# Local attention of the third phase in two passes: maxima first, key-major products after

## The chip, the cores and the metric

The kernel runs on the 8 cores of one Trainium2 chip as one program. Each core works on its own 2 sequences of 512 tokens with 256 features. The time is the device time in microseconds of the slowest core; lower is better. TensorE is called PE, VectorE DVE, ScalarE ACT, GpSimd POOL and SyncE SP, as in the profile.

## The reference

Four layers follow each other on x (16 sequences, 512 tokens, 256 features): a segment attention, a mixture of experts, a local attention beside a linear recurrence with its own MLP, and a second mixture of experts. The change lies in the third:

```python
h = _layernorm(x, ln1_g, ln1_b)
q, k, v = heads(h @ WQ + bQ), heads(h @ WK + bK), heads(h @ WV + bV)   # H = 16, DH = 16
scores = jnp.einsum('bhqd,bhkd->bhqk', q, k) / jnp.sqrt(jnp.float32(DH))
diff = i[:, None] - i[None, :]
allowed = (diff >= 0) & (diff < WIN)                                   # WIN = 128
scores = jnp.where(allowed, scores, -jnp.inf)
attn = jax.nn.softmax(scores, axis=-1)
ao = jnp.einsum('bhqk,bhkd->bhqd', attn, v)
attn_out = ao @ WO + bO
ssm_out = states(h @ Bw, A) @ Cw
x1 = x + g * attn_out + (1.0 - g) * ssm_out                            # g = sigmoid(h @ Wg + bg)
return x1 + gelu(_layernorm(x1, ln2_g, ln2_b) @ W1 + b1) @ W2 + b2
```

## The kernel before

A core holds its activations in SBUF through four phases, whose buffers carry the prefixes a_, b_, c_ and d_. The changed one, `attn1_phase`, is c_. It runs once for each of the two sequences (`it` 0 and 1), with T = 4 tiles of 128 tokens. The end of one sequence's body already issues the first work of the next.

The order of the work is written out by hand: each engine has a `body(it)` with a loop over steps n, in which an `if` places every helper; the engines meet by semaphores alone. An engine runs its instructions in that order, so whatever stands behind a waiting instruction waits too.

Two heads of 16 features lie beside each other, and q and k are first spread: `spread_qk` (L2252, eight times, PAIRS1 = 8) multiplies them by 0/1 matrices, so that each head occupies 64 rows, four groups of 16. The groups hold the four combinations of the rounded part and the remainder of q and k; one product over 64 rows in fp32r thus gives the sum of all. `q4_copy` (ACT) and `k4_copy` (DVE, L2018) take the results out of PSUM.

Then come NS = 32 steps per sequence, step n for query tile i = n//8 and pair of heads j = n%8. A query tile needs its own key tile and the one before it, hence 256 keys (128 for i = 0, called narrow below). A step is:

- PE `scores`: the mask as a product of an identity with the window in bf16 (L2284), and on it two products with 64 rows (L2288), queries in partitions and keys in columns.
- DVE `maxima` (L2039): one reduction over both heads, negated.
- ACT `exp` (L1848): two exponentials with the maximum as bias, each with its sum accumulated.
- DVE `inverse_sums` (L2047); then the probabilities are multiplied by the inverse, on DVE in the 8 steps of NORMALISED_ON_DVE and on POOL in the other 24 (L1694).
- PE `transposes` (L2305), LAG_T = 3 steps later: four of 128x128, so that keys lie in partitions; ACT `pT_copy` (L1860) takes them out.
- PE `values` (L2324), LAG_P = 5 steps later: four products 128x32 into the output of a tile, feature-major, 32 rows for a head of which 16 are zero.

When a query tile is complete, ACT `ao_hi` (L1872) and DVE `ao_lo` (L2059) split its 512 columns into a rounded part and a remainder, PE `state_output` (L2334) adds the recurrence's share and `attention_output` multiplies by wo, whose rows are padded to 32 for a head, OC = 4 chunks and twelve products. DVE or POOL mix the two with the gates (L2119 and on). DVE also does the next phase's or sequence's norms between the steps (L1949, L2071 scales the gates).

## Time and profile before

| | us |
|---|---|
| median of 3 runs | 784.19 (784.12 to 786.13) |
| profiled execution, its own time | 787.16 |
| its span, slowest core (core 4) | 785.1 |
| PE busy | 647.4 (82%) |
| DVE busy | 486.3 (62%) |
| ACT busy | 355.3 (45%) |
| POOL busy | 252.1 (32%) |

The page is of the slowest core. A timeline row gives the start, the duration, the engine, the line, the operation, output and inputs, partitions and columns, and how many instructions the row joins. A duration reaches from the start to the modelled end and overlaps the next one, so what an operation costs in a full queue is the distance from its start to the next start. In square brackets stands how long the engine was idle before it, and who released it. A row of the table by stage has the stretch, its length, the busy us of PE, PE's weight loads, DVE, ACT and POOL with their instruction counts in brackets, then PE's granted clock (1.00 is 2.4 GHz, 0.50 is 1.2), the share of DMA and GB/s. The stretch 440.90 to 528.40 is the attention block of sequence 0 from the first spread product to the last values, 572.00 to 644.20 is the block of sequence 1.

### The profile page before, as it was taken

How to read it: one execution, taken by the hardware profiler on the slowest of the kernel's cores; microseconds unless marked ns; L12 is line 12 of the kernel's file. 1: busy time of each engine (PE TensorE's matmuls, PEld its weight loads, DVE VectorE, ACT ScalarE, POOL GpSimd, SP SyncE). 2: the span in 40 equal slices, each digit the busy share in tenths (PEclk: the TensorE clock that was granted, in tenths of full speed). 3: DMA queues.
4: the chain of work that ended last, by engine and by line, in shares of the span. 5: the costliest groups of instructions: out<-in, count | busy, mean ns of one | idle time of the engine just before them, and what ended most of it. 6: DMA issues, size and time to landing. Idle time of an engine off the chain costs nothing. (4 is left out here: it accounts for less than half of the span.)

```text
span 785.1 us, 19603 instructions; the slowest of 8 cores (762.6 to 785.1 us)
## 1 busy us (share of the span) xinstructions
PE 647.4 (82%) x8220; PEld 517.2 (66%) x8220; DVE 486.3 (62%) x1066; ACT 355.3 (45%) x763; POOL 252.1 (32%) x275
## 2 busy tenths in 40 slices
PE   4467679898887867898965899998989996788896
PEld 3356568777776766677754645666865665767685
DVE  3296776667676555788885653567266554346866
ACT  3526553445452313353441465662478762443521
POOL 1176223422422003241356063544227641032200
PEclk9769878899999977999995965999999997969999
DMA  8812211112111004700000000000000040000000
GB/s 195 257 30 56 51 35 30 30 30 69 31 43 30 12 9 115 305 0 1 1 0 1 0 1 1 1 1 1 1 2 1 2 167 1 0 1 1 0 28 28
DMA packets 11287, 30.77 MB, mean 39 GB/s; under 512 B 1856, under 2 KB 6720, under 8 KB 10304
## 3 DMA queue, kind: packets, MB, share of 16 engines
q1 hardware_dynamic: 11200, 29.53, 13.3%
q8 instruction: 65, 1.06, 0.6%
q14 instruction: 22, 0.18, 0.1%
HBM read 19.03 MB, written 2.10 MB: 27 GB/s over the span
## 5 line engine op out<-in xcount | busy, mean ns | idle before, releaser
L1694 POOL TENSOR_TENSOR c_prob<-c_prob,c_inv 128x512 f32<-128x512 f32 (+1 forms) x48 | 45.3, 946 | 94.5 <-DVE c_inv L2047 94.3
L2039 DVE TENSOR_REDUCE c_nmax<-c_s_ps 128x2 f32<-128x512 f32 (+1 forms) x64 | 39.8, 621 | 57.7 <-PE c_s_ps L2288 57.6
L1848 ACT ACTIVATE c_prob<-c_s_ps,c_nmax 128x256 f32<-128x256 f32 (+1 forms) x128 | 56.2, 445 | 39.5 <-DVE c_nmax L2039 39.1
L986 POOL TENSOR_TENSOR a_swap<-a_swap,a_consts 128x512 f32<-128x512 f32 x16 | 25.4, 1588 | 112.0 <-DMA a_swap<-a_raw 112.0
L76 PE MATMUL a_w_ps<-a_xT_hi,a_wqk_hi 128*128 128x256 f32 x128 | 44.0, 344 | 8.3 <-ACT a_raw L1040 4.4
L1373 PE MATMUL a_w_ps<-a_mem,a_sT 64*32 64x65 f32 x1856 | 26.9, 237 | 19.9 <-ACT a_mem L1065 16.8
L2305 PE MATMUL c_t_ps<-c_consts,c_prob 128*128 128x128 f32 x224 | 42.6, 311 | 0.7 <-POOL c_prob L1694 0.7
L77 PE MATMUL a_w_ps<-a_xT_hi,a_wqk_lo 128*128 128x256 f32 x128 | 40.7, 318 | 0.0
L78 PE MATMUL a_w_ps<-a_xT_lo,a_wqk_hi 128*128 128x256 f32 x128 | 40.5, 317 | 0.0
L1373 PEld LDWEIGHTS a_w_ps<-a_mem,a_sT 64*32 64x32 f32 x1856 | 21.5, 111 | 27.7 <-ACT a_mem L1065 20.2
L1860 ACT COPY c_pT<-c_t_ps 128x512 f32<-128x512 f32 (+1 forms) x64 | 34.1, 533 | 7.0 <-PE c_ab_ps L2324 6.7
L76 PEld LDWEIGHTS a_w_ps<-a_xT_hi,a_wqk_hi 128*128 128x128 f32 x128 | 29.7, 232 | 10.3 <-issue 5.5
L76 PE MATMUL b_y_ps<-b_wd_hi,b_h_hi 128*128 128x256 f32 x72 | 22.4, 311 | 16.9 <-DVE stream L527 12.0
L1039 ACT ACTIVATE a_expo<-a_w_ps 128x512 f32<-128x512 f32 x32 | 19.3, 602 | 32.9 <-PE a_w_ps L78 29.8
L2096 DVE TENSOR_TENSOR c_ff_lo<-c_ff,c_ff_hi 128x512 fp32r<-128x512 f32 x16 | 11.8, 740 | 36.0 <-ACT c_ff_hi L1892 36.0
L2288 PE MATMUL c_s_ps<-c_k,c_q 64*128 64x256 f32 (+1 forms) x128 | 34.1, 350 | 0.0
L2305 PEld LDWEIGHTS c_t_ps<-c_consts,c_prob 128*128 128x128 f32 x224 | 25.9, 152 | 9.5 <-issue 2.4
L2288 PEld LDWEIGHTS c_s_ps<-c_k,c_q 64*128 64x128 f32 x128 | 21.1, 206 | 15.2 <-issue 13.4
L1443 PE MATMUL a_w_ps<-a_v,a_pT 32*32 32x64 f32 x1024 | 21.1, 240 | 10.7 <-ACT a_v L1017 8.0
L77 PEld LDWEIGHTS a_w_ps<-a_xT_hi,a_wqk_lo 128*128 128x128 f32 x128 | 29.8, 233 | 0.0
L78 PEld LDWEIGHTS a_w_ps<-a_xT_lo,a_wqk_hi 128*128 128x128 f32 x128 | 29.4, 230 | 0.0
L76 PE MATMUL b_gu_ps<-b_xT_hi,b_wgu_hi 128*128 128x512 f32 x72 | 29.3, 407 | 0.0
(369 smaller groups left out, 2113.1 us busy)
## 6 DMA issues: line engine op xcount, KB each, us to landing
a_swap<-a_raw SPq DMA_DIRECT2D x64, 128.0 KB, 2.3
b_wgu_raw<-ffn_wgu_d SPq DMA_DIRECT2D x1, 2304.0 KB, 21.9
a_wqk_raw<-attn_wqk_d SPq DMA_DIRECT2D x4, 512.0 KB, 8.3
c_w_raw<-attn_w SPq DMA_DIRECT2D x2, 1024.0 KB, 17.2
d_wgu_raw<-ffn_wgu_d SPq DMA_DIRECT2D x1, 2048.0 KB, 8.6
b_wd_raw<-ffn_wd_d SPq DMA_DIRECT2D x1, 1152.0 KB, 6.6
a_wv_raw<-attn_wv_d SPq DMA_DIRECT2D x2, 512.0 KB, 14.3
a_wo_raw<-attn_wo_d SPq DMA_DIRECT2D x2, 512.0 KB, 13.6
```

The lines of the kernel that those rows point to most:

```text
L76: nc.tensor.matmul(out, w[0], x[0], start=start, stop=False, **options)
L77: nc.tensor.matmul(out, w[1], x[0], start=False, stop=False, **options)
L78: return nc.tensor.matmul(out, w[0], x[1], start=False, stop=stop, **options)
L986: nc.gpsimd.tensor_tensor(q_sw, q_sw, table(sin), ALU.mult)
L1373: ins = nc.tensor.matmul(into[s * SEG:(s + 1) * SEG, r, j], sT[d, (n // T * T + j) % (2 * PU), a, tok], mem[d, s, j], start=True, stop=True)
L1443: ins = nc.tensor.matmul(bank_c[q, h * DH:(h + 1) * DH], pT[q, h], v[q, n % VR, h * DH:(h + 1) * DH], start=True, stop=True)
L1694: return eng.tensor_tensor(p, p, inv[:, n % 4].unsqueeze(2).to_broadcast([P, 2, KB])[:, :, keys_], ALU.mult)
L1848: last = nc.scalar.activation(prob[:, n % 4, h, keys_of(i)], s_ps[:, n % 2, h, keys_of(i)], ACT.Exp, bias=nmax[:, n % 4, h:h + 1], accum_o ...
L1860: nc.scalar.copy(pT[:, n % 2, :, b[0]:2], t_ps[:, n % 2, :, b[0]:2]).then_inc(pT_ready, 1)
L2039: nc.vector.tensor_reduce(nmax[:, n % 4], s_ps[:, n % 2, :, keys_of(i)], AX.X, ALU.max, negate=True).then_inc(max_ready, 1)
L2288: last = nc.tensor.matmul(s_ps[:, n % 2, h, keys_of(i)], q4[r4, slot, i * P:(i + 1) * P], k4[r4, slot, keys_], start=False, stop=(h == 1), ...
L2305: last = nc.tensor.transpose(t_ps[:, n % 2, h, b], prob[:, n % 4, h, b * P:(b + 1) * P], ident)
```

## The change

The attention runs in units of two pairs of heads, 16 to a sequence (UNITS), in two passes over 31 steps (STEPS1).

Pass 1, units 0 to 15: `scores` are computed query-major as before, without the mask product. DVE `tensor_tensor_reduce` adds the window, writes the sum back to PSUM and takes the maximum of one head (L2046). Nothing else is done with these scores. After the eight pairs of a tile, `negate_maxima` splits the negated maxima into rounded part and remainder, `rows_up` (PE, L2313) transposes them to rows, `rows_copy` (ACT) takes them out, and SP writes them by two DMAs (`place_rows`) into 16 rows of every slot of q4. Those rows are free because the spread matrices no longer carry the combination of the two remainders. `k4_copy` adds `chosen`, which holds a 1 in just the rows of the pair's own maximum.

Pass 2, LAG_T = 11 units later: `shifted_scores` computes the mask (L2327) and the same products with k and q exchanged (L2329), keys in partitions and queries in columns, one key tile against its own and the next query tile. The product subtracts the maximum. ACT takes one exponential of 512 columns for a pair, without bias and sum. One unit later `values` (L2346) multiplies it directly. The column of v that was zero is one, so the sum of the probabilities comes out beside the output. When a query tile is complete, ACT copies it (`oT_copy`), PE turns it token-major (L2357), DVE takes the inverse of the sums and multiplies (L2064, L2065), PE turns it back (L2365), and `ao_hi` and `ao_lo` take 256 columns in place of 512. wo is no longer padded, OC = 2, six products for an output.

On PE, sequence 0, around the place where pass 2 begins. Before, four instructions of a step in a fixed rotation (c_s_ps scores, c_t_ps transposes, c_o_ps and c_ab_ps outputs):

```order
1390 L2284 MATMUL c_s_ps<-c_maskb,c_identb 128x512
1391 L2288 MATMUL c_s_ps<-c_k,c_q 128x256 x2
1392 L2305 MATMUL c_t_ps<-c_consts,c_prob 128x128 x4
1393 L2324 MATMUL c_ab_ps<-c_pT,c_v 32x128 x4
1394 L2284 MATMUL c_s_ps<-c_maskb,c_identb 128x512
```

And now, on the same engine:

```order
1351 L2304 MATMUL c_s_ps<-c_k,c_q 128x256 x16
1352 L2313 MATMUL c_ab_ps<-c_consts,c_minus_max 32x128
1353 L2304 MATMUL c_s_ps<-c_k,c_q 128x256 x10
1354 L2327 MATMUL c_t_ps<-c_maskb,c_identb 128x512
1355 L2329 MATMUL c_t_ps<-c_q,c_k 128x256 x2
...
1362 L2304 MATMUL c_s_ps<-c_k,c_q 128x256 x2
1363 L2327 MATMUL c_t_ps<-c_maskb,c_identb 128x512
1364 L2329 MATMUL c_t_ps<-c_q,c_k 128x256 x2
1365 L2346 MATMUL c_o_ps<-c_prob,c_v 32x128 x4
1366 L2346 MATMUL c_ab_ps<-c_prob,c_v 32x128 x4
```

The mask and the transposes have left pass 1, which is scores alone; from unit 11 on scores of both passes alternate, and a unit's eight values products stand behind them, four for either of two query tiles.

On DVE, sequence 0, the first steps. Before (c_nmax maxima, c_psum sums, BN_STATS of the next sequence's norm):

```order
518 L2018 CAST c_k<-c_ab_ps 128x512
519 L2039 TENSOR_REDUCE c_nmax<-c_s_ps 128x2
520 L2047 RECIPROCAL c_inv<-c_psum 128x2
521 L1949 BN_STATS c_stats<-stream 128x6
522 L2018 CAST c_k<-c_o_ps 128x512
```

And now, on DVE, the end of pass 1 and what follows it:

```order
655 L2046 ISA c_s_ps,c_maxima_of<-c_s_ps,c_consts 128x256
656 L2046 ISA c_maxima_of 128x1
657 L2046 ISA c_s_ps,c_maxima_of<-c_s_ps,c_consts 128x256
658 L2046 ISA c_maxima_of 128x1
659 L2056 TENSOR_SCALAR c_minus_max<-c_maxima_of 128x16
660 L2057 SCALAR_TENSOR_TENSOR c_minus_max<-c_maxima_of,c_minus_max 128x16
661 L111 TENSOR_SCALAR normed<-stream,ln_mv,ln_scales 128x256 x2
662 L2064 RECIPROCAL c_inv<-c_s_ps 128x16
663 L2065 TENSOR_TENSOR c_ao<-c_s_ps,c_inv 128x256
```

One reduction for a pair has become two operations of two instructions each, and the inverse is taken once for a tile, behind the token-major turn, instead of once for a pair.

The core of the diff. Left out are the declarations, the bodies of the engines other than PE, in which the helpers named above take their new places, and the renamed semaphores:

```diff
 MF = DFF // P
-LAG_T, LAG_P = 3, 5
 ROWS = 32
-NORMALISED_ON_DVE = (5, 8, 11, 14, 19, 27, 30, 31)
+UNITS = 4 * T
+LAG_T, LAG_P = 11, 12
+STEPS1 = 31
+UNIT_BUFS = 3
 MIXED_ON_POOL = 2
 LN2_TILES = range(T - 1), range(T - 1, T)
-OC = H1 * ROWS // P
+OC = D // P
...
+            def place_rows(it, i):
+                sp.wait_ge(rows_ready, it * T + i + 1)
+                for s in range(2):
+                    rows_of = max_rows[s * H1:(s + 1) * H1].unsqueeze(1).to_broadcast([H1, PAIRS1, P])
+                    into = q4[s * 4 * DH1 + 3 * DH1:(s + 1) * 4 * DH1, :, i * P:(i + 1) * P].bitcast(F32)
+                    sp.dma_start(into, rows_of).then_inc(rows_in, 16)
+                sp.wait_ge(rows_in, (it * T + i + 1) * 32)
+            for it in range(NSEQ):
+                for i in range(T):
+                    place_rows(it, i)
+            sp.wait_ge(t_ready, NSEQ * NS)
             meanwhile(sp)
...
-            def normalise(it, n):
-                if n in NORMALISED_ON_DVE:
-                    return
-                pool.wait_ge(inv_ready, it * NS + n + 1)
-                scale_by_inverse(nc.gpsimd, n).then_inc(norm_ready_pool, 1)
...
             def exp(it, n):
-                i = n // PAIRS1
-                G = it * NS + n
-                act.wait_ge(max_ready, G + 1)
-                after(act, t_ready, G - 3)
-                for h in range(2):
-                    last = nc.scalar.activation(prob[:, n % 4, h, keys_of(i)], s_ps[:, n % 2, h, keys_of(i)], ACT.Exp, bias=nmax[:, n % 4, h:h + 1],
-                                                accum_out=psum[:, n % 4, h:h + 1])
-                last.then_inc(exp_ready, 1)
...
+            def oT_copy(it, b):
+                act.wait_ge(pv_done, it * UNITS + 4 * b + 4)
+                after(act, tok_in_psum, it * T + b)
+                nc.scalar.copy(oT_sb[:].rearrange("p g q -> p (g q)"), oT[b].rearrange("p g q -> p (g q)")).then_inc(oT_copied, 1)
...
             def k4_copy(it, j):
                 dve.wait_ge(k4_in_psum, it * PAIRS1 + j + 1)
-                after(dve, s_ready, it * NS)
-                nc.vector.tensor_copy(k4[:, j], k4_banks[j]).then_inc(k4_ready, 1)
+                after(dve, t_ready, it * NS)
+                nc.vector.tensor_scalar(k4[:, j], k4_banks[j % 2], chosen[:, j:j + 1], None, ALU.add).then_inc(k4_ready, 1)
...
-                after(dve, exp_ready, G - 3)
-                nc.vector.tensor_reduce(nmax[:, n % 4], s_ps[:, n % 2, :, keys_of(i)], AX.X, ALU.max, negate=True).then_inc(max_ready, 1)
...
+                for a_ in range(2):
+                    j = 2 * u + a_
+                    last = nc.vector.tensor_tensor_reduce(s_ps[:, s, a_, keys_of(i)], s_ps[:, s, a_, keys_of(i)], window[:, keys_of(i)], 1.0, -3e38, ALU.add, ALU.max,
+                                                          maxima_of[:, i % 2, s, j:j + 1])
+                last.then_inc(max_ready, 1)
+            def negate_maxima(it, i):
+                dve.wait_ge(max_ready, it * NS + (i + 1) * PAIRS1)
+                after(dve, rows_in_psum, it * T + i)
+                m = maxima_of[:, i % 2].rearrange("p s j -> p (s j)")
+                hl = minus_max[:].rearrange("p s j k -> p (s j) k")
+                link(nc.vector.tensor_scalar(hl[:, :, 0], m, -1.0, None, ALU.mult))
+                nc.vector.scalar_tensor_tensor(hl[:, :, 1], m, -1.0, hl[:, :, 0].bitcast(F32), ALU.mult, ALU.subtract).then_inc(minus_max_ready, 1)
...
+            def normalise(it, b):
+                dve.wait_ge(tok_in_psum, it * T + b + 1)
+                after(dve, aoT_in_psum, it * T + b)
+                heads = tok_ps.rearrange("p (h e) -> p h e", e=ROWS)
+                link(nc.vector.reciprocal(inv[:], heads[:, :, DH1]))
+                nc.vector.tensor_tensor(ao[:], heads[:, :, 0:DH1], inv[:].unsqueeze(2).to_broadcast([P, H1, DH1]), ALU.mult).then_inc(ao_ready, 1)
...
+                if i == 0:
+                    pe.wait_ge(q4_ready, it * PAIRS1 + 2 * u + 2)
+                    pe.wait_ge(k4_ready, it * PAIRS1 + 2 * u + 2)
                 if n == 0:
                     after(pe, result_ready, it * T)
+                after(pe, max_ready, G - 1)
+                keys_ = slice(max(i - 1, 0) * P, (i + 1) * P)
+                r4 = slice(s * 4 * DH1, (s + 1) * 4 * DH1)
+                for a_ in range(2):
+                    last = nc.tensor.matmul(s_ps[:, s, a_, keys_of(i)], q4[r4, 2 * u + a_, i * P:(i + 1) * P], k4[r4, 2 * u + a_, keys_], start=True, stop=True)
+                last.then_inc(s_ready, 1)
...
+            def rows_up(it, i):
+                pe.wait_ge(minus_max_ready, it * T + i + 1)
+                if i == 0:
+                    pe.wait_ge(k4_ready, (it + 1) * PAIRS1)
+                after(pe, rows_ready, it * T + i)
+                nc.tensor.transpose(rows_ps, minus_max[:].rearrange("p s j k -> p (s j k)").bitcast(F32), ident).then_inc(rows_in_psum, 1)
...
+            def shifted_scores(it, n):
+                b, s, u = n // PAIRS1, n % 2, n % PAIRS1 // 2
+                G = it * NS + n
+                w = queries_of(b)
+                if n % PAIRS1 == 0:
+                    pe.wait_ge(rows_in, (it * T + min(b + 1, T - 1) + 1) * 32)
+                if n == 0:
+                    pe.wait_ge(mask_ready, 1)
+                    after(pe, h2T_ready, it * DC)
                 after(pe, exp_ready, G - 1)
...
+                r4 = slice(s * 4 * DH1, (s + 1) * 4 * DH1)
+                nc.tensor.matmul(t_ps[:, s, :, 0:w], identb[:], maskb[:, :, 0:w], start=True, stop=False, skip_group_check=True)
+                for a_ in range(2):
+                    last = nc.tensor.matmul(t_ps[:, s, a_, 0:w], k4[r4, 2 * u + a_, b * P:(b + 1) * P], q4[r4, 2 * u + a_, b * P:b * P + w], start=False, stop=True, skip_group_check=True)
                 last.then_inc(t_ready, 1)
...
-            def values(it, n):
...
+            def values(it, k):
+                b, u = divmod(k, 4)
+                G = it * UNITS + k
...
+                if k == 0:
                     pe.wait_ge(vg_ready, (it + 1) * T)
...
-                    g, quarter = divmod(head_of(j, h), P // ROWS)
-                    for b in blocks_of(i):
-                        last = nc.tensor.matmul(oT[i][quarter * ROWS:(quarter + 1) * ROWS, g], v[:, i - 1 + b, head_of(j, h)], pT[:, n % 2, h, b], start=(b == blocks_of(i)[0]), stop=(b == 1))
+                    pe.wait_ge(q4_ready, (it + 1) * PAIRS1)
+                if u == 0:
+                    after(pe, oT_copied, it * T + b)
+                for ahead in range(2 if b < T - 1 else 1):
+                    for quarter in range(4):
+                        a_, s = divmod(quarter, 2)
+                        rows_ = slice(quarter * ROWS, (quarter + 1) * ROWS)
+                        last = nc.tensor.matmul(oT[b + ahead][rows_, u], v[:, b, 4 * u + quarter], prob[:, G % UNIT_BUFS, s, a_, ahead * P:(ahead + 1) * P],
+                                                start=(u == 0 and (ahead == 1 or b == 0)), stop=(ahead == 0), skip_group_check=True)
                 last.then_inc(pv_done, 1)
+            def token_major(it, b):
+                pe.wait_ge(oT_copied, it * T + b + 1)
+                if b == 0:
+                    pe.wait_ge(max_ready, (it + 1) * NS)
+                after(pe, ao_ready, it * T + b)
+                for g in range(T):
+                    last = nc.tensor.transpose(tok_ps[:, g * P:(g + 1) * P], oT_sb[:, g], ident)
+                last.then_inc(tok_in_psum, 1)
+            def feature_major_again(it, b):
+                pe.wait_ge(ao_ready, it * T + b + 1)
+                after(pe, aolo_ready, it * T + b)
+                for c in range(DC):
+                    last = nc.tensor.transpose(aoT_ps[:, c * P:(c + 1) * P], ao[:].rearrange("p h e -> p (h e)")[:, c * P:(c + 1) * P], ident)
+                last.then_inc(aoT_in_psum, 1)
...
+                for n in range(STEPS1 - 1):
+                    for j in (2 * n + 2, 2 * n + 3):
+                        if j < PAIRS1:
+                            spread_qk(it, j)
+                    if n in (5, 9, 13, 17):
+                        rows_up(it, (n - 5) // 4)
+                    k = n - LAG_T
+                    if n < UNITS:
+                        scores(it, 2 * n)
+                    if 0 <= k < UNITS:
+                        shifted_scores(it, 2 * k)
+                    if n < UNITS:
+                        scores(it, 2 * n + 1)
+                    if 0 <= k < UNITS:
+                        shifted_scores(it, 2 * k + 1)
+                    if n in (17, 21, 25, 29):
+                        token_major(it, (n - 17) // 4)
+                    if n in (18, 22, 26):
+                        feature_major_again(it, (n - 18) // 4)
+                    if n in (19, 23, 27):
+                        state_output(it, (n - 19) // 4)
+                    if n in (20, 24, 28):
+                        attention_output(it, (n - 20) // 4)
+                    if 0 <= n - LAG_P < UNITS:
...
+                    if n in (23, 26) and not last_step(it):
+                        h_transposes(it + 1, (n - 23) // 3)
...
+                feature_major_again(it, T - 1)
...
-    for r in range(4):
+    for r in range(3):
         m = s * 4 * DH1 + r * DH1 + d
         spread[p, quarter, r % 2, m] = DH1 ** -0.5
         spread[p, quarter, 2 + r // 2, m] = 1
-    wo = np.pad(WO.reshape(H1, DH1, D), ((0, 0), (0, ROWS - DH1), (0, 0)))
+    chosen = np.zeros((P, PAIRS1), f32)
+    for row in range(2 * PAIRS1):
+        chosen[[3 * DH1 + row, 7 * DH1 + row], row // 2] = 1
```

## Rows read from the trace of the kernel before

**Rows 1.** The page's first line: span, and all cores.

```profile
span 785.1 us, 19603 instructions; the slowest of 8 cores (762.6 to 785.1 us)
```

**Rows 2.** Table by stage, core 4: busy us and count of each engine, clock.

```profile
440.90:528.40 87.50, 85.50 (x515) 52.63 (x515) 43.66 (x106) 55.81 (x179) 39.77 (x49) 0.80 0.00 1
572.00:644.20 72.20, 70.94 (x514) 45.57 (x512) 43.60 (x106) 53.61 (x177) 37.62 (x44) 1.00 0.09 34
...
457.20:491.20 34.00, 34.00 (x141) 18.55 (x140) 12.05 (x28) 17.50 (x58) 13.63 (x16) 0.50 0.01 1
...
400.00:420.00 20.00, 9.31 (x46) 7.93 (x46) 15.62 (x25) 3.62 (x4) 12.45 (x11) 0.73 0.00 1
```

**Rows 3.** Timeline of PE, a step at half clock.

```profile
481.25 1.08 PE L2324 MATMUL c_ab_ps<-c_pT,c_v 128*32 128x128 f32 x8
482.26 0.61 PE L2284 MATMUL c_s_ps<-c_maskb,c_identb 128*128 128x512 bf16 x1
```

**Rows 4.** Timeline of PE, a step at full clock.

```profile
497.28 0.64 PE L2324 MATMUL c_ab_ps<-c_pT,c_v 128*32 128x128 f32 x8
497.85 0.39 PE L2284 MATMUL c_s_ps<-c_maskb,c_identb 128*128 128x512 bf16 x1
498.17 0.50 PE L2288 MATMUL c_s_ps<-c_k,c_q 64*128 64x256 f32 x2
498.60 0.66 PE L2305 MATMUL c_t_ps<-c_consts,c_prob 128*128 128x128 f32 x4
499.19 0.64 PE L2324 MATMUL c_o_ps<-c_pT,c_v 128*32 128x128 f32 x8
```

**Rows 5.** Timeline of PE, in the first attention output.

```profile
490.93 0.41 PE L77 MATMUL c_c_ps<-c_wo_hi,c_aoT_lo 128*128 128x256 f32 x1
```

**Rows 6.** Timeline of PE, a narrow step of tile 0.

```profile
453.71 0.28 PE L2284 MATMUL c_s_ps<-c_maskb,c_identb 128*128 128x256 bf16 x1
453.93 0.43 PE L2288 MATMUL c_s_ps<-c_k,c_q 64*128 64x128 f32 x2
454.29 0.44 PE L2305 MATMUL c_t_ps<-c_consts,c_prob 128*128 128x128 f32 x2
454.66 0.41 PE L2324 MATMUL c_o_ps<-c_pT,c_v 128*32 128x128 f32 x4
455.00 0.28 PE L2284 MATMUL c_s_ps<-c_maskb,c_identb 128*128 128x256 bf16 x1
```

**Rows 7.** Timeline of PE, the first spread product of sequence 0.

```profile
440.89 0.51 PE L2252 MATMUL c_ab_ps<-c_q_hi,c_spread_hi 128*128 128x512 f32 x1 [0.85 <-DVE c_gate L2012]
```

**Rows 8.** Timeline of DVE, the first steps of sequence 0.

```profile
445.94 0.42 DVE L2039 TENSOR_REDUCE c_nmax<-c_s_ps 128x2 f32<-128x256 f32 x1 [1.25 <-PE c_s_ps L2288]
...
448.69 0.69 DVE L2018 CAST c_k<-c_ab_ps 128x512 fp32r<-128x512 f32 x1 [0.21 <-PE c_ab_ps L2252]
449.30 0.41 DVE L2039 TENSOR_REDUCE c_nmax<-c_s_ps 128x2 f32<-128x256 f32 x1
449.63 0.15 DVE L2047 RECIPROCAL c_inv<-c_psum 128x2 f32<-128x2 f32 x1
449.71 0.41 DVE L1949 BATCH_NORM_STATS2 c_stats<-stream 128x6 f32<-128x256 f32 x1
```

**Rows 9.** Lines view, shapes apart, of DVE: count, busy us, mean ns.

```profile
L2039 DVE TENSOR_REDUCE c_nmax<-c_s_ps 128x2 f32<-128x512 f32 x48 | 33.1, 689 | 53.4 <-PE c_s_ps L2288 53.3
...
L2071 DVE TENSOR_SCALAR c_gate<-c_gate 128x1024 f32<-128x1024 f32 x2 | 1.8, 892 | 0.0
```

**Rows 10.** Timeline of ACT, a copy of 512 columns out of PSUM.

```profile
476.29 0.59 ACT L1872 CAST c_aoT_hi<-c_o_ps 128x512 fp32r<-128x512 f32 x1
```

**Rows 11.** The page's DMA issues, the last number us to landing.

```profile
a_swap<-a_raw SPq DMA_DIRECT2D x64, 128.0 KB, 2.3
```

**Rows 12.** Timeline, the last attention output of sequence 1 and its mix.

```profile
646.31 0.39 PE L76 MATMUL c_c_ps<-c_wo_hi,c_aoT_hi 128*128 128x256 f32 x1 [0.82 <-DVE c_aoT_lo L2059]
...
648.04 0.42 DVE L2119 TENSOR_TENSOR c_t<-c_gate,c_c_ps 128x256 f32<-128x256 f32 x1 [1.10 <-PE c_c_ps L78]
```

284 lines of the change are left out of this document (119 added, 165 removed).

## The prediction

> **What bounds the kernel now.** I read the page's head first, then the table by stage, then the timelines of single engines. The slowest core spans 785.1 us, the quickest 762.6 [rows 1]. The change touches only the attention inside the third phase, which runs twice, once for each sequence. On the slowest core the first attention block takes 87.5 us, the second 72.2 [rows 2]. In both PE is busy nearly all the time (85.5 and 70.9 us), DVE 44, ACT 54 to 56, POOL 38 to 40. So PE sets the length of these blocks, and the engines that the change relieves most, POOL and ACT, are not the bound. The first block is longer because its clock was at half from 457.2 to 491.2 [rows 2]. There PE was busy for all 34.0 us and stayed at 0.50.
>
> A step before handles one pair of heads of one query tile. At half clock its four values products take 1.01 us from start to start [rows 3]. At full clock the parts of a step are: values 0.57, mask 0.32, two score products 0.43, four transposes 0.59, together 1.91 [rows 4] (a product 128*32 or a transpose of fp32 can leave two records, so x8 is four products). The stretch at half clock ended at 491.2, while PE was in the products of the first attention output [rows 5]. The narrow steps of the first tile take 0.22, 0.36, 0.37 and 0.34, together 1.29 [rows 6].
>
> **The change, pass 1.** It keeps the query-major scores but drops their mask. A pair now costs PE 0.43, and a unit of two pairs 0.86. DVE adds the window and takes the maximum in one operation on each head, 256 columns, and each of these is two instructions, the long one and a 128x1 one. The trace of before has no such operation. Lower bound: a 256-column reduction 0.33 from start to start and a small one 0.08 (449.30, 449.63, 449.71), 0.41 in all. Upper bound: the busy times of the same rows without any overlap, 0.42 and 0.15, that is 0.57 [rows 8]. I take 0.46, nearer to the pipelined rows, since the operations stand back to back. A unit of four is then 1.84 us on DVE, 1.64 to 2.28 by the bounds. DVE, not PE, bounds this pass: PE's 0.86 leaves it idle more than half the time. On tile 0, with 128 columns, I take 0.32 each, 1.28 a unit.
>
> The old reduction covered a pair of two heads in one 512-column instruction of 0.69 busy [rows 9]; two new ones take 0.92. The Trainium skill's "VectorE: DVE Perf Modes", section "Rules for kernel authors", calls the reduction on a hot path the slowest DVE operation and advises restructuring, which speaks for this change. If the new pair cost no more than the 0.69 of the old reduction, a wide unit would be 1.38, each half some 3 us shorter, and the total 789. No row of before shows the new operation, so I leave this as the low side.
>
> Now the way to unit 11, where pass 2 begins. From the first spread product (440.89 [rows 7]) to the first reduction (445.94 [rows 8]) before: 5.05. The new order puts one more 512-column copy of k in front (0.61, 448.69 to 449.30), so 5.7. Unit 0: 1.28 and a statistics operation of the next norm, 0.33, 1.6. Units 1 and 2 have two copies each as well: 2x2.85 = 5.7. Unit 3: 1.6. Units 4 to 9 and half of unit 10: 6.5x1.84 = 12.0. Two negations at 2x0.17 each: 0.7. Gate scaling, 0.89 [rows 9]: 0.9. Sum: 28.2 us. PE waits for DVE in most of it.
>
> **Pass 2.** Transposes of the probabilities and their copies are gone. Per unit PE has two masks and four key-major products (2x(0.32+0.43) = 1.5) and eight values products (2x0.57 = 1.14, the same work as two steps before). Unit 11 with its pass 1 scores: 0.86+1.5 = 2.4. Units 12 to 15: 4x(0.86+1.5+1.14) = 14.0; DVE's 1.84 hides beneath 3.5. Units 16 to 22: 7x2.64 = 18.5. The last key tile with its 128 columns: 8x(0.22+0.36) = 4.6, values 1.14+4x0.57 = 3.4. Sum: 42.9 us.
>
> Added PE work: four transposes of the rows of maxima, sixteen to token-major, eight back to feature-major, 28x0.15 = 4.1. State outputs and the two attention outputs inside the block: three times 0.6 and twice six products; twelve products and the wait for their end took 1.73 before, 646.31 to 648.04 [rows 12], so 0.85 for six: 1.8+1.7 = 3.5. Sum 7.6.
>
> Added waits: the values of a new tile wait for the copy of the last output, which stands on ACT behind two exponentials of 512 columns. A 512-column ACT copy is 0.59 busy [rows 10]. PE has scores of about 1.5 to put before them. I take 1.3 once and 0.6 twice: 2.5. The rows of maxima go up at units 5, 9, 13 and 17 and are waited for at units 11, 11, 15 and 19, through a transpose, an ACT copy and two DMAs on SP, whose queue holds nothing else there. The page's frequent small DMA, in another phase, takes 2.3 from issue to landing [rows 11]. Tile 1 is the tight one: 0.15+0.6+2.3 and hand-overs, 3.3 to 3.5, against two units of 1.84. The work of units 9 and 10 hides it and I cost it at nothing; with that cover gone it is 0.5 once a half. POOL's normalisation is gone, 24 of 32 steps, and ACT's copies too, but both were under PE: nothing.
>
> Block at full clock: 28.2+42.9+7.6+2.5 = 81.2, say 81. The second block goes from 72 to 81, **+9**. The first goes from 87.5 to 81, **-6.5**, if the clock is kept.
>
> **The clock.** From 400 to 420 PE was busy 9.3 us of 20 and its granted clock was 0.73 [rows 2]. Pass 1 is as light: 0.86 of 1.84. So I expect the clock to be low in pass 1, where it costs nothing: at half clock the scores of a unit take 0.86x1.01/0.57 = 1.5, still below 1.84. It then costs in the first units of pass 2 until it comes back. I take one unit and a half: 0.77x(2.4+0.5x3.5) = 3.2, so **+3** in each half.
>
> **The tails.** Between the last values and the last attention output stand, new: a copy of 0.6, four transposes of 0.6, normalising 0.4 and 0.1, two transposes of 0.3, about 2.0 and three more hand-overs of 0.2 (an estimate from the 0.21 for which DVE waited for PE at 448.69). Saved: half of the copy (0.3), half of the subtraction (0.3), six products (0.7). So 2.6-1.3 = +1.3, and DVE's mix stands ahead of the normalising: **+2** in the last half, **+1** in the first, which has PE work of the second sequence beside it. The halved lower half of wo and the window's conversion, moved behind the gates, are worth **-1** at most.
>
> Total: 9-6.5+6+3-1 = +10.5. The sum was made on an execution whose slowest core spans 785.1 and whose own time is 787.16; the median of the runs is 784.19. Added to the median this is 794.7, **795 us**. The quickest core, with two blocks at full clock, would be at 762.6+18+8 = 789, and is not the slowest.
>
> **The rivals.**
> A, the forecast: a DVE-bound pass 1, low clock there, back soon in pass 2. With operations of 0.41 instead of 0.46 it is 791 (6.5x4x0.05 = 1.3 a half, and the same on the narrow units), with 0.52 it is 799. 790 to 801, chance 0.42.
> B: the clock stays low in pass 2 until an attention output, as it did from 457 to 491 with PE full. That comes at unit 20. Units 11 to 19 at half clock cost 0.77x(2.4+14.0+4x2.64) = 20.8, less the 3 already counted: +18. One half so: 813; both: 831. For it: the 34 us in rows 2. Against it: the second block kept 1.00 through, with the same steps. Chance 0.25, most of it for one half.
> C: the clock never falls: 795-6 = 789. Chance 0.10.
> D, on the faster side: the four values products of a key tile go to four different quarters of the array's columns in rotation, where before the four products of a step went to two. If such products run beside each other, eight take about what two narrow ones take now, 0.35 in place of 1.14, 0.8 less in each of 14 units, 11 us a half: 795-22 = 773. With half of that overlap it is 784. It makes the kernel faster from 0.5 us saved in a unit on (2x14x0.5 = 14). Against it: in the narrow steps the two values products, in two quarters, take 0.34, more than half of the 0.57 for four [rows 4, 6]. The Trainium skill's "TensorE: Matmul & The Clock Gate", section "Part 3: Packing small matmuls", says that products in different column groups run concurrently, three of them 2.38 times as fast. By that rule D holds; the two rows do not agree with it. Chance 0.15.
> E: the new DVE operation, which writes its 256 columns back to PSUM beside the maximum, takes more than the upper bound of 0.57, say 0.65: 0.19x4x6.5 = 5 a half and a little on the narrow units, 806. Chance 0.08.
>
> **How the numbers follow.** Faster by over 0.3% (about what a measurement here can tell from no change; below 781.8): D, but for its weakest part, and some luck elsewhere, 0.15. Within 0.3%, up to 786.5: the rest of D and the low edge of C, 0.09. Slower: 0.76. The range leaves out the deepest part of D and what lies above both halves of B: 777 to 831. The likeliest case alone has 790 to 801.
>
> **What would show it.** The changed kernel's stages should show a pass 1 of 28 us from first spread product to first key-major product with DVE busy above 80% and PE idle before its scores with DVE as releaser; unit starts 1.84 apart there; a step of 3.5 in units 12 to 15 and 2.64 after; a clock below 1.00 in pass 1. A values group of eight at 1.14 kills D, at 0.35 it proves it. The clock at units 11 to 20 tells A from B. I am wrong if PE waits in pass 2 for ACT or for the rows of maxima by more than 1 us a tile, or if DVE's operation lies outside 0.41 to 0.57.

## The result and the profile after

| | us |
|---|---|
| before, median of 10 runs | 785.98 |
| after, median of 10 runs | 819.22 |
| ratio | 1.043, 95% interval 1.0409 to 1.0451 |
| predicted | 795, range 777 to 831 |

The kernel became 33 us slower. The direction was forecast, the size was not: 10.5 us were worked out, a third of what came. Some executions, in e1 and e11 most of them, fell in a slower state in which the four cores of one half of the chip show a lower clock than the others; the ratios compare executions without it, the medians are of all, and for e1 there is no ratio.

The cores are close together now, 807.7 to 815.4 us, and all show a lower mean clock. Here are three of the eight cores of the kernel after (span, mean granted clock):

```profile
core 1: 807.7 us, clock 0.829
...
core 4: 813.6 us, clock 0.822
...
core 7: 815.4 us, clock 0.824
```

The table by stage of the kernel after, core 7, answers to [rows 2]. The first row is the first block, the next three are its head, the rest of pass 1 and pass 2, then comes the second block:

```profile
435.20:532.50 97.30, 90.10 (x464) 52.38 (x464) 41.51 (x175) 29.99 (x58) 16.10 (x25) 0.58 0.04 6
435.20:447.40 12.20, 9.47 (x44) 6.62 (x45) 9.28 (x35) 6.92 (x11) 0.00 (x0) 1.00 0.00 0
447.40:463.20 15.80, 12.59 (x37) 7.86 (x37) 15.13 (x80) 1.03 (x3) 8.85 (x15) 0.59 0.11 18
463.20:532.50 69.30, 68.05 (x385) 37.90 (x384) 17.10 (x63) 22.03 (x44) 7.25 (x10) 0.50 0.03 5
583.60:669.70 86.10, 79.25 (x459) 46.01 (x457) 40.07 (x173) 29.15 (x56) 13.19 (x19) 0.66 0.04 7
```

The blocks take 97.3 and 86.1 us where before they took 87.5 and 72.2. Pass 2 runs at 0.50 from end to end in the first block, 69.3 us, with PE busy for 68.05 of them. The work between the blocks also suffers, since the clock is not back at once. It took 43.6 us before and takes 51.1 now. Two rows, of the kernel before (core 4) and after (core 7):

```profile
528.40:572.00 43.60, 39.04 (x218) 32.01 (x215) 22.54 (x47) 16.53 (x25) 12.12 (x14) 1.00 0.00 1
```

```profile
532.50:583.60 51.10, 44.81 (x231) 37.19 (x228) 24.66 (x52) 17.12 (x27) 12.14 (x14) 0.90 0.00 1
```

The slowest core's difference adds up: the block starts 5.7 earlier (435.2 against 440.9, another core), +9.8 in it, +7.5 between, +13.9 in the second, +4.8 behind it, 30.3 = 815.4 - 785.1. (In the kernel before the first spread product of the second block starts at 572.73. Counted from there, the two middle terms are +6.8 and +14.6.)

In the timeline of PE (after, core 7) a group of eight values products is the two rows L2346, and the first three rows are pass 1, which waits for DVE:

```profile
447.41 0.91 PE L2304 MATMUL c_s_ps<-c_k,c_q 64*128 64x128 f32 x4 [1.43 <-DVE c_maxima_of L2046]
...
452.64 1.56 PE L2304 MATMUL c_s_ps<-c_k,c_q 64*128 64x256 f32 x4 [0.20 <-DVE c_maxima_of L2046]
454.39 1.56 PE L2304 MATMUL c_s_ps<-c_k,c_q 64*128 64x256 f32 x4 [0.20 <-DVE c_maxima_of L2046]
...
481.40 0.66 PE L2346 MATMUL c_o_ps<-c_prob,c_v 128*32 128x128 f32 x8
481.82 0.65 PE L2346 MATMUL c_ab_ps<-c_prob,c_v 128*32 128x128 f32 x8
482.41 0.61 PE L2327 MATMUL c_t_ps<-c_maskb,c_identb 128*128 128x512 bf16 x1
482.95 0.79 PE L2329 MATMUL c_t_ps<-c_q,c_k 64*128 64x256 f32 x2
...
486.26 0.66 PE L2346 MATMUL c_ab_ps<-c_prob,c_v 128*32 128x128 f32 x8 [1.25 <-ACT c_oT_sb L1859]
```

A unit of pass 1 is 1.75 us apart (452.64, 454.39). Eight values products take 1.01 us at half clock (481.40 to 482.41), as much as four did in [rows 3]. The wait in front of the first values of the second tile is 1.25. The new DVE operation stands in the timeline of DVE as a pair, here at pass 1's wide units:

```profile
450.31 0.46 DVE L2046 CUSTOM_DVE_ANT_0 c_s_ps<-c_s_ps,c_consts 128x256 f32<-128x256 f32 x1
450.69 0.13 DVE L2046 DVE_READ_ACCUMULATOR2_ANT c_maxima_of<- 128x1 f32 x1
450.69 0.46 DVE L2046 CUSTOM_DVE_ANT_0 c_s_ps<-c_s_ps,c_consts 128x256 f32<-128x256 f32 x1
451.07 0.13 DVE L2046 DVE_READ_ACCUMULATOR2_ANT c_maxima_of<- 128x1 f32 x1
```

It costs 0.38 from start to start; the short second instruction lies beside the next long one. And the tail of the last half, which answers to [rows 12]:

```profile
673.39 0.44 PE L2365 MATMUL c_s_ps<-c_consts,c_ao 128*128 128x128 f32 x2 [2.26 <-DVE c_ao L2065]
...
674.75 0.39 PE L76 MATMUL c_c_ps<-c_wo_hi,c_aoT_hi 128*128 128x256 f32 x1 [0.49 <-DVE c_aoT_lo L2071]
```

### The profile page after: what moved, and what is told of

It is laid out like the page before. It is cut to its first block and busy times, and to the rows that moved or that the text cites. A ratio compares the mean times of both kernels' runs of the same rounds, so it can differ in the third digit from the quotient of the medians.

```text
span 815.4 us, 19119 instructions; the slowest of 8 cores (807.7 to 815.4 us)
## 1 busy us (share of the span) xinstructions
PE 663.9 (81%) x8132; PEld 520.9 (64%) x8132; DVE 482.2 (59%) x1210; ACT 305.5 (37%) x523; POOL 204.0 (25%) x227
## 5 line engine op out<-in xcount | busy, mean ns | idle before, releaser
L1847 ACT ACTIVATE c_prob<-c_t_ps 128x512 f32<-128x512 f32 (+1 forms) x64 | 34.8, 544 | 84.1 <-PE c_t_ps L2329 84.1
L2046 DVE CUSTOM_DVE_ANT_0 c_s_ps<-c_s_ps,c_consts 128x256 f32<-128x256 f32 (+1 forms) x128 | 46.4, 416 | 17.6 <-PE c_s_ps L2304 16.4
L2304 PE MATMUL c_s_ps<-c_k,c_q 64*128 64x256 f32 (+1 forms) x128 | 41.1, 438 | 8.0 <-DVE c_maxima_of L2046 7.8
L2329 PE MATMUL c_t_ps<-c_q,c_k 64*128 64x256 f32 (+1 forms) x128 | 46.1, 456 | 0.0
L2329 PEld LDWEIGHTS c_t_ps<-c_q,c_k 64*128 64x128 f32 x128 | 29.7, 288 | 23.6 <-issue 22.7
L2304 PEld LDWEIGHTS c_s_ps<-c_k,c_q 64*128 64x128 f32 x128 | 26.3, 272 | 20.4 <-DVE c_maxima_of L2046 12.8
L2327 PE MATMUL c_t_ps<-c_maskb,c_identb 128*128 128x512 bf16 (+1 forms) x64 | 34.1, 532 | 0.0
L1765 POOL TENSOR_TENSOR c_t<-c_mixed 128x256 f32<-128x256 f32 x4 | 2.9, 726 | 113.1 <-ACT c_mixed L1865 66.0
L78 PE MATMUL b_gu_ps<-b_xT_lo,b_wgu_hi 128*128 128x512 f32 x72 | 29.6, 411 | 0.0
L77 PE MATMUL b_gu_ps<-b_xT_hi,b_wgu_lo 128*128 128x512 f32 x72 | 29.5, 410 | 0.0
```

Source lines behind the costliest of these rows:

```text
L77: nc.tensor.matmul(out, w[1], x[0], start=False, stop=False, **options)
L78: return nc.tensor.matmul(out, w[0], x[1], start=False, stop=stop, **options)
L1847: nc.scalar.activation(prob[:, G // 2 % UNIT_BUFS, s, :, 0:w], t_ps[:, s, :, 0:w], ACT.Exp).then_inc(exp_ready, 1)
L2046: last = nc.vector.tensor_tensor_reduce(s_ps[:, s, a_, keys_of(i)], s_ps[:, s, a_, keys_of(i)], window[:, keys_of(i)], 1.0, -3e38, ALU.add ...
L2304: last = nc.tensor.matmul(s_ps[:, s, a_, keys_of(i)], q4[r4, 2 * u + a_, i * P:(i + 1) * P], k4[r4, 2 * u + a_, keys_], start=True, stop=True)
L2327: nc.tensor.matmul(t_ps[:, s, :, 0:w], identb[:], maskb[:, :, 0:w], start=True, stop=False, skip_group_check=True)
```

## The experiments

Two questions were open: why the clock was low all through pass 2 and what that is worth, and why eight values products cost what four did. In the diffs "dense" products are 128 rows by 512 columns in fp32r, the form of the projections. Nobody reads their results.

**Filling pass 1 with light products (e1).**

```diff
+            def fill(it, n):
+                if not 2 <= n < LAG_T:
+                    return
...
+                for _ in range(FILLERS):     # FILLERS = 1, called behind each scores()
+                    nc.tensor.matmul(t_ps[:, 0], identb[:], maskb[:], start=True, stop=True)
```

> The changed kernel with one extra PE product behind each group of two scores in units 2 to 10 of pass 1 (identity times the window in bf16, 512 columns, two a unit), written to a PSUM bank that pass 2 overwrites. Nobody reads them. Theory 1 (the clock falls because PE waits for DVE in pass 1, and the half clock of pass 2 is the larger part of the loss): the granted clock is 1.00 through pass 2, a unit of 16 to 22 goes from 3.55 to about 2.1 us, the blocks from 97 and 86 to 72 to 76 each, the total from 819 to 780 to 792. Theory 2 (the clock falls whatever PE does there, as in the attention of before on some cores, where PE was full): the clock is still 0.50 in pass 2 and the time is 815 to 825.

Measured: 836.2 us. The clock fell all the same on every core, early in pass 1. Three of the eight cores had it back about the first attention output, two of these ended at 808 and 809; those that were low to the end of pass 2 ended up to 834:

```profile
core 0: 808.3 us, clock 0.844
core 1: 834.2 us, clock 0.803
...
core 7: 809.3 us, clock 0.838
```

By this run alone theory 2 looked right. It only shows that these two bf16 products a unit did not hold the clock.

**The old form of pass 1 (e2).**

```diff
-                for a_ in range(2):
-                    last = nc.vector.tensor_tensor_reduce(s_ps[:, s, a_, ...], ..., window[...], ..., maxima_of[...])
+                last = nc.vector.tensor_reduce(maxima_of[:, i % 2, s, 2 * u:2 * u + 2], s_ps[:, s, :, keys_of(i)], AX.X, ALU.max)
...
+                nc.tensor.matmul(s_ps[:, s, :, keys_of(i)], identb[:], maskq[:, :, keys_of(i)], start=True, stop=False, skip_group_check=True)
```

> The changed kernel with pass 1 done as before the change: the mask as a product on PE, and one reduction over two heads on DVE. A unit of pass 1 then costs PE 1.5 us at full clock and DVE 1.2, so that PE bounds it. Theory 1 (clock): PE is no longer idle, the clock stays up in pass 2 or falls later, total 775 to 795. Theory 2: clock low in pass 2 all the same; pass 1 at half clock is then 2.5 a unit instead of 1.76, total 825 to 835.

Measured: 861.46 us, ratio 1.091 (1.073 to 1.109). The clock was low in pass 1 again, so that PE's added masks were paid at half clock. The price came out worse than either theory had it. So to keep pass 1 off PE is right as long as the clock is low.

**The order of the values products (e3, e4).** The two loops exchanged, once in the kernel after, once in the one before.

```diff
-                for ahead in range(2 if b < T - 1 else 1):
-                    for quarter in range(4):
+                for quarter in range(4):
+                    for ahead in range(2 if b < T - 1 else 1):
```

> The changed kernel with the two loops of the values products exchanged, so that the two products of one quarter of the columns follow each other instead of going round the four quarters. If neighbouring products in different quarters run beside each other, a group of eight goes from 1.01 us at half clock to 1.7 to 2.0, and the total rises by 16 to 30 us. If the price of 1.01 comes from something else (the weights' side or the key-major layout), a group stays at 1.01 and the total within 3 us of 819.

```diff
-                for h in range(2):
-                    g, quarter = divmod(head_of(j, h), P // ROWS)
-                    for b in blocks_of(i):
+                for b in blocks_of(i):
+                    for h in range(2):
+                        g, quarter = divmod(head_of(j, h), P // ROWS)
...
```

> The kernel before with only the two loops of the values products exchanged, so that two quarters of the columns alternate. If products in different quarters run beside each other, four of them go from 0.57 us to 0.3 to 0.4 at full clock, and the total falls by 7 to 16 us, to 769 to 778. If what saves time is the rotation through all four quarters, or nothing of the sort, it stays at 785.

Measured: 819.31 (ratio to before 1.040, 1.030 to 1.049) and 785.03 (1.001, 0.996 to 1.006). Neither moved. The group of eight without rotation (timeline of PE, e3, core 6) still ends 1.03 us after its start:

```profile
477.19 0.67 PE L2346 MATMUL c_o_ps<-c_prob,c_v 128*32 128x128 f32 x8
477.61 0.68 PE L2346 MATMUL c_ab_ps<-c_prob,c_v 128*32 128x128 f32 x8
478.22 0.79 PE L2304 MATMUL c_s_ps<-c_k,c_q 64*128 64x256 f32 x2
```

So the order inside a group did not matter here. The next run asked whether the number of quarters does.

**All products of a step in one quarter (e7).** In the kernel before:

```diff
-                    g, quarter = divmod(head_of(j, h), P // ROWS)
+                    g, quarter = 2 * (j % 2) + h, j // 2
```

> The kernel before with the four values products of a step in one quarter of the columns instead of two (the output rows of the heads are permuted, so the result is not the reference's). The rows so far fit a group's price of 0.13 us and 0.22 for each product in its fullest quarter: narrow 1 each 0.34, wide 2 each 0.57, eight in four quarters 0.57. Theory: four in one quarter take 1.0 at full clock and 1.85 at half, and the total rises by 20 to 35 us. Rival (the number of products or of outputs sets the price, not the quarters): the group stays at 0.57, total 785.

Measured: 799.37, ratio 1.017 (1.014 to 1.020). The group of four at full clock (timeline of PE, core 7), 0.99 us instead of the 0.57 of [rows 4]:

```profile
500.46 1.06 PE L2324 MATMUL c_o_ps<-c_pT,c_v 128*32 128x128 f32 x8
501.45 0.38 PE L2334 MATMUL c_c_ps<-c_cw_hi,c_state_hl 128*128 128x256 f32 x1
```

The price of the theory (0.13 + 4 x 0.22 = 1.0) is met. A group costs what its fullest quarter costs. The total rose by less than expected, 13 us instead of 20 to 35. The longer groups were paid at full clock: in the first block six of the eight cores kept 1.00 throughout and the other two lost it for about 10 us only. That this is the whole of the difference is not shown.

**A burst ahead of pass 2 (e5), and one in the kernel before (e8).**

```diff
+                for r in range(BURST):       # BURST = 16, at the start of unit 11
+                    nc.tensor.matmul(c_ps[:].rearrange("p a d -> p (a d)"), wqk[0][:, r % DC, 0:P], hT_hl[0][:, r % DC], start=True, stop=True)
```

> The changed kernel with 16 dense PE products (128 rows, 512 columns, fp32r, the form of the query and key projections, behind which the clock came back at 535) in one run at the start of unit 11, into a PSUM bank that is free there. Nobody reads them. Theory 1 (the loss is the half clock of pass 2; a short dense stretch brings the clock back and the steps of pass 2 then keep it, as the second block of before kept it): the burst costs 4 to 7 us, then 1.00 through pass 2; units 16 to 22 take 2.1 instead of 3.55 us; the first block goes from 97.7 to about 80, total 785 to 800. Theory 2 (the steps of pass 2 do not hold the clock themselves, so it falls again within a few units): 1.00 only for a few us behind the burst, total 820 to 835.

Measured: 823.52, ratio 1.049 (1.043 to 1.055). The clock came back in the burst and was lost again (timeline of PE, core 7):

```profile
466.05 6.41 PE L2320 MATMUL c_c_ps<-c_hT_hi,c_wqk_hi 128*128 128x512 f32 x16
...
479.15 0.50 PE L2305 MATMUL c_s_ps<-c_k,c_q 64*128 64x256 f32 x2
...
481.67 0.50 PE L2305 MATMUL c_s_ps<-c_k,c_q 64*128 64x256 f32 x2
...
487.01 0.43 PE L2353 MATMUL c_ab_ps<-c_prob,c_v 128*32 128x128 f32 x8 [1.25 <-ACT c_oT_sb L1860]
...
488.45 0.61 PE L2334 MATMUL c_t_ps<-c_maskb,c_identb 128*128 128x512 bf16 x1
```

A unit with both passes takes 2.52 us at full clock (479.15 to 481.67), against 4.27 at half. After the wait of 1.25 for ACT's copy at unit 16 the mask product is back at its half-clock 0.61. That place gave the next theories.

> The kernel before with one burst of the same 16 dense products in step 10 of sequence 0, where the clock had fallen on most cores. Theory: cores at half clock there come back behind it and save 10 to 15 us of steps for 5 to 7 us of burst; cores at full clock pay 3.8; the slowest core falls from 785 to 775 to 782. Rival: the clock does not come back or falls again, total 788 to 795.

Measured: 782.89, ratio 0.997 (0.994 to 1.000). The burst brought the clock back on the four cores that were low when it came, and cost about what it gave.

**Dense products throughout pass 1 (e6).** As in e1, but two dense products behind each group of scores.

```diff
-                    nc.tensor.matmul(t_ps[:, 0], identb[:], maskb[:], start=True, stop=True)
+                    nc.tensor.matmul(t_ps[:, 0].rearrange("p a k -> p (a k)"), wqk[0][:, 0, 0:P], hT_hl[0][:, 0], start=True, stop=True)
```

> The changed kernel with two dense products of the same form (128 rows, 512 columns, fp32r) behind each group of two scores in units 2 to 10, four a unit. At full clock a unit of pass 1 is then 0.86 + 4x0.24 = 1.8 us of PE, at half clock 3.2. Theory 1 (the fall comes from the light PE work of pass 1, and the bf16 products of the earlier run were too light): the clock holds from unit 2 through pass 2, total 780 to 795. Theory 2 (it falls whatever stands there): 0.50 in pass 2, and units 2 to 10 become 3.2 us instead of 1.76, total 840 to 850.

Measured: 806.81, ratio 1.027 (1.024 to 1.030), between the two theories. The table by stage of core 0 shows why. The clock holds through pass 1 and into pass 2, then there are 5 us in which PE is busy for 3.49 only, and it is gone:

```profile
475.00:480.00 5.00, 4.75 (x55) 2.91 (x52) 3.31 (x17) 2.39 (x4) 0.00 (x0) 1.00 0.18 30
480.00:485.00 5.00, 3.49 (x46) 2.06 (x43) 2.13 (x10) 2.86 (x5) 0.00 (x0) 1.00 0.00 0
485.00:490.00 5.00, 5.00 (x29) 2.66 (x28) 1.00 (x3) 1.45 (x3) 0.00 (x0) 0.55 0.16 26
```

Most of the idle time in those 5 us is one wait, for ACT's copy (timeline of PE, same core):

```profile
484.26 0.43 PE L2356 MATMUL c_ab_ps<-c_prob,c_v 128*32 128x128 f32 x8 [1.25 <-ACT c_oT_sb L1860]
```

All eight cores have this wait once in each block. In the first block the clock falls 1.0 to 1.4 us after its end, in the second between 0.1 us before its end and 0.5 us after it. It then stays low for 24 or 48 us in the first block and for 20 us in the second.

**One copy moved (e9).** e6, and on ACT:

```diff
+                    if n in (16, 20, 24, 28):
+                        oT_copy(it, (n - 16) // 4)
                     if 0 <= n - LAG_T < UNITS:
                         exp(it, 2 * (n - LAG_T))
                         exp(it, 2 * (n - LAG_T) + 1)
-                    if n in (16, 20, 24, 28):
-                        oT_copy(it, (n - 16) // 4)
```

> The version with four dense extra products a unit in pass 1 (806.8 us, clock at 1.00 until about unit 16 on every core, 0.50 after), with the copy of the finished output (ACT, units 16, 20, 24, 28) ahead of the unit's two exponentials. Theory 3 (the second fall comes from PE's waits at unit 16, 0.5 and 1.3 us for ACT): the wait at the first values of a tile shrinks from 1.25 to at most 0.5 us, the clock holds through pass 2, units 16 to 22 take 2.1, total 780 to 790. Theory 4 (the units from 16 on, without pass 1's scores, are themselves too light for the clock): it falls there again, total 800 to 808.

Measured: 777.49, ratio to the kernel before 0.988 (0.982 to 0.994), and 29 us less than e6. Theory 3 holds, theory 4 falls. The table by stage (core 2, the slowest) has both blocks at 1.00, the third row is pass 2 of the first block but for its first 0.8 us:

```profile
438.80:509.30 70.50, 67.92 (x495) 41.39 (x500) 41.33 (x173) 29.97 (x57) 15.43 (x24) 1.00 0.05 9
563.90:628.10 64.20, 62.94 (x473) 37.77 (x477) 36.87 (x166) 25.21 (x50) 13.27 (x19) 1.00 0.06 9
...
470.00:509.30 39.30, 38.29 (x377) 23.52 (x379) 15.53 (x59) 22.02 (x43) 6.54 (x9) 1.00 0.05 8
```

(The second row begins behind the fourth spread step, some 5 us into its block.) And a group of eight values products at full clock, on the same core, in a unit with no wait at its front:

```profile
482.06 0.42 PE L2356 MATMUL c_ab_ps<-c_prob,c_v 128*32 128x128 f32 x8
482.31 0.40 PE L2356 MATMUL c_o_ps<-c_prob,c_v 128*32 128x128 f32 x8
482.64 0.28 PE L2314 MATMUL c_ab_ps<-c_consts,c_minus_max 128*32 128x128 f32 x1
```

**Variations on it (e10, e11, e14) and the copy alone (e13).** e10 adds one dense product to each of units 15 to 22:

```diff
+                if 8 <= n < 24 and s == 0:
+                    nc.tensor.matmul(t_ps[:, s].rearrange("p a k -> p (a k)"), wqk[0][:, 0, 0:P], hT_hl[0][:, 0], start=True, stop=True, skip_group_check=True)
```

> The same with one dense product (128 rows, 512 columns, fp32r) ahead of one of the two key-major groups of each of units 15 to 22, overwritten by that group. Cost 0.24 a unit at full clock, 2 us a half. Theories 3 and 4 both expect the clock at 1.00 until the outputs of the last tiles; total 784 to 794. If it falls all the same between 16 and 22, neither is right about what the chip wants there, total 805 to 812.

Measured: 781.75, ratio 0.999 (0.994 to 1.005). The clock held, as it did without them, and the products cost 4 us. e11 is e10 with FILLERS = 1, two dense products in a unit of pass 1 instead of four:

> The same with two dense products a unit in pass 1 instead of four. At full clock a unit of pass 1 is then 0.86 + 0.47 = 1.33 of PE beneath 1.6 of DVE, so pass 1 is bound by DVE again and 0.5 us a unit shorter (9 units, 4 to 5 us a half). If the clock holds with that: total 775 to 785, at or below the kernel before. If PE's waits for DVE let it fall: the clock is 0.50 from unit 4 or so until pass 2, total 800 to 815.

Measured: 837.71, ratio 1.064 (1.054 to 1.075), worse than either case had it. The clock fell in pass 1 of the first block on every core. Three cores got it back after 44 us, four after 65 and one after 96. e14 is e9 with three dense products a unit, `fill(it, n, 1)` behind the second group of scores:

> The fastest variant of the changed kernel so far (four dense extra products a unit in pass 1, copy first, 777.5 us) with three dense products a unit instead of four. PE of a unit of pass 1 goes from 2.19 to 1.95 us, 2 us less a half. If the clock holds as with four: 772 to 776. If it falls on some cores as with two: 785 to 835, and the edge lies between three and four.

Measured: 777.44, ratio 0.985 (0.975 to 0.994). It does not differ from e9. e13 is the kernel after with nothing but the moved copy:

> The changed kernel with the copy of the finished output ahead of the unit's exponentials, and no extra products. If the two falls are separate (light pass 1, then waits at unit 16), the clock is at 0.50 from unit 3 on in any case and the copy only saves its wait, 1 us a half: 815 to 819. If the wait at unit 16 alone keeps the clock down, it comes back in pass 2 and the total is 795 to 805.

Measured: 823.85, ratio 1.044 (1.034 to 1.054). The copy alone gives nothing in the total. The table by stage of its slowest core shows the clock gone in pass 1 and low in pass 2. The third row holds its return, at 510, and the last is the low stretch of the second block:

```profile
450.00:465.00 15.00, 10.74 (x37) 6.59 (x36) 14.48 (x75) 1.62 (x4) 6.78 (x13) 0.68 0.06 10
465.00:500.00 35.00, 34.59 (x194) 18.32 (x194) 14.75 (x66) 10.65 (x19) 2.07 (x3) 0.50 0.07 12
500.00:530.00 30.00, 28.57 (x218) 17.73 (x214) 8.69 (x20) 13.17 (x27) 7.99 (x11) 0.83 0.01 2
588.50:670.50 82.00, 79.32 (x414) 45.16 (x414) 28.58 (x125) 23.14 (x46) 14.29 (x20) 0.50 0.08 19
```

So the moved copy did change when the clock came back, and on all eight cores alike: in the first block after 55 us at 0.50 where the kernel after has 85, in the second after 82 where it has 58. The two nearly cancel. Why the second block got worse is not shown.

There are two falls, the one in pass 1 and the one at unit 16. With either one left the kernel stayed slower than the one before (e6 by 2.7%, e13 by 4.4%); it was faster only with both taken away (e9, e14).

**The kernel before with its clock held (e12).** One dense product ahead of the mask in steps 1 to 11 of sequence 0:

```diff
+                if it == 0 and 1 <= n < 12:
+                    nc.tensor.matmul(s_ps[:, n % 2].rearrange("p h k -> p (h k)"), wqk[0][:, 0, 0:P], hT_hl[0][:, 0], start=True, stop=True, skip_group_check=True)
```

> The kernel before with one dense product ahead of the mask in steps 1 to 11 of sequence 0 (overwritten by the mask), 11 x 0.24 = 2.6 us. Theory: in the narrow steps this keeps the clock on all cores, none is at half for 34 us, and the slowest core comes down by 10 to 14 us: 772 to 780. Rival: the clock falls in the narrow steps all the same on some cores: 785 to 790.

Measured: 777.98, ratio 0.990 (0.984 to 0.996). Every core stayed at 1.00 in that block. So with the clock held in both, the two-pass attention (777.5) and the old one (778.0) take the same time. Either is about 1% faster than the kernel before. e9 and e14 are the fastest of the two-pass kind and carry products that serve the clock alone; with them e9's first pass 1 takes 30.4 us (438.8 to 469.2) against the 28.0 of the kernel after.

## Why the prediction missed, point by point

**PE is the bound, POOL and ACT are not.** Right. In pass 1 DVE was busy for 15.13 of 15.8 us and in pass 2 PE for 68.05 of 69.3, so the relief of POOL and ACT had nothing to shorten. Where ACT was late, it was by the place of one copy.

**Pass 1 is bound by DVE, 28.2 us to unit 11.** The total is right, 28.0 (435.2 to 463.2). Its parts were off both ways. The operation costs 0.38 from start to start, below the lower bound of 0.41, and 0.25 in the narrow form instead of 0.32: the second instruction is hidden and has no price of its own. In its place stands a hand-over of some 0.23 a unit, because scores at half clock take 1.56 of the 1.75. At full clock pass 1 would be shorter than forecast, by an estimate from 4 x 0.38 = 1.52 a unit; no run has it without extra products. The new pair costs 0.38 + 0.38 = 0.76 where the old reduction cost 0.61 from start to start, so no gain was left in it. The prediction had drawn on the section "Rules for kernel authors" of the Trainium skill's page "VectorE: DVE Perf Modes", by which a reduction is the slowest DVE operation. These rows do not agree with it: what replaced the reduction is the slower of the two.

**Values products: eight cost 1.14.** Wrong, 0.57. The step that failed was the reading of [rows 4, 6] against rival D: two products at 0.34 and four at 0.57 were taken as a sign that quarters don't overlap. Both groups used two quarters, one product each and two each, so the rows could not tell whether quarters overlap. e7 settles it with 0.99 for four in one quarter. The change fills all four quarters and gets twice the products for the same time; that was rival D, in some 0.7 of the size written for it. Against the sum it gives 0.57 us in each of 12 units of a half and 0.2 in each of the four narrow ones, 7.7 us where D had 11. The page "TensorE: Matmul & The Clock Gate" of the Trainium skill, section "Part 3: Packing small matmuls", says that products in different column groups run concurrently. The groups in e9 (eight in 0.58) and e7 (0.99) agree.

**Pass 2 at full clock: 42.9, and 7.6 and 2.5 beside it, 53.0.** Too high. e9 has 40.1 for it (from 469.2, which is 0.43 after the start of the scores ahead of it, to 509.3). The values products are 7.7 of the difference. Units with both passes take 2.52 instead of 3.5: 0.57 of it is values, the rest goes with scores on rows 0 to 63 and on rows 64 to 127 that run in pairs at the same time, which the timelines show as starts 0.01 apart (timeline of PE, e9, core 2):

```profile
470.28 0.38 PE L2339 MATMUL c_t_ps<-c_q,c_k 64*128 64x256 f32 x1
470.29 0.38 PE L2305 MATMUL c_s_ps<-c_k,c_q 64*128 64x256 f32 x1
```

So the block would have been 28 + 40 = 68 us with the clock, not 81, and the second half would have gained 4. That is worked out, not run: what holds the clock in e9 costs part of it.

**The clock: +3 in each half.** This step failed, and it is the cause of the miss. I had the fall in pass 1 right (0.59 in 447.4 to 463.2 on core 7, and a fall there on every core) and nearly its being free there. I then let the clock come back after a unit and a half, and no row of before stood behind that figure. Pass 2 is dense, 68.05 of 69.3 us busy, and stayed at 0.50 to the end of the block: 69.3 against 40.1, +29 in the first half. In the second half the clock was low from 597 to 655. The row that could have warned was the one quoted, 457 to 491, PE full and 0.50 for 34 us. Rival B used it and was the mechanism. Its end of the low stretch, the attention output of unit 20, came true in the second half only. There the mask product is 0.61 long ahead of the return and 0.39 behind it, two us after that output (timeline of PE, after, core 7):

```profile
652.84 0.41 PE L78 MATMUL c_c_ps<-c_wo_lo,c_aoT_hi 128*128 128x256 f32 x1
...
654.20 0.61 PE L2327 MATMUL c_t_ps<-c_maskb,c_identb 128*128 128x512 bf16 x1
...
655.37 0.39 PE L2327 MATMUL c_t_ps<-c_maskb,c_identb 128*128 128x512 bf16 x1
```

In the first half three attention outputs passed, now of six products each, and the clock came back at about 535, in the projections of the next sequence. Why an output sufficed in one half and not in the other stays open. B's prices were also too high for half clock (values 2.02 instead of 1.01), so that both halves at B gave 831 and not the measured 819. By size, two errors met: the clock costs far more than +3, the values far less than 1.14. That the result lies between the two cases written for B is luck to that extent.

**Stalls and tails.** The wait for the copied output was 1.25 (forecast 1.3), and the later ones of 0.6 vanished under units of 3.5 us. The rows of maxima were never waited for. From the last values to the attention output it is 5.4 us instead of 2.8 (669.34 to 674.75, before 643.54 to 646.31), and the mix starts 6.4 after them instead of 4.5 (675.75, before 648.04), +1.9 as forecast. What I priced right as time I missed as a cause: where the clock was full until then, the 1.25 at unit 16 went with its second loss (e5, e6), and without that wait it stayed (e9, 29 us less than e6).

**Not in the sum at all.** The work between the blocks, +7.5, and behind them, +4.8 with 2 of tail in it. A clock that is low at the end of the first block is paid for by the work behind it.

## What to carry to other kernels

When PE's work in a stage is made light, ask not only what that stage costs but with which clock it hands over, and price everything up to the next stretch from which the trace shows a rise. A wait of one microsecond in a stage bound by PE can cost more than ten times itself where the clock was full (29 us for one wait in each half, e6 against e9), so the place of a copy that PE waits for can matter more than its length. Where the clock was already low, the same move gave nothing in the total (e13). fp32 products with 32 output columns were worth spreading over all four quarters of the array, and their group is counted by the fullest one.
